# Grouped attention in two-head units without block-diagonal keys, with self-attention's value projection issued in four groups

**Trace summary.** One profiled execution on the slowest core, in us unless ns is written; L12 is line 12 of the kernel. 1 busy time (PEld: TensorE's weight loads), 2 busy tenths in 40 slices (PEclk: granted clock), 3 DMA queues, 4 the chain that ended last, 5 costly groups with the idle time before them and its releaser, 6 DMA issues. The chain is left out here.

```text
span 1623.4 us, 36665 instructions
## 1 busy us (share of the span) xinstructions
PE 1512.0 (93%) x14882; PEld 880.5 (54%) x14882; DVE 990.2 (61%) x1792; ACT 1096.3 (68%) x1655; POOL 614.5 (38%) x282
## 2 busy tenths in 40 slices
PE   4899999999999999999978777999999699999997
PEld 2455555555555555554544443444544488888885
DVE  5655555555555555655542465338870489989885
ACT  3588888888888888888860351227880277888785
POOL 1455555555555555555520240330000201146564
PEclk9899999999999999999998788999999799999999
DMA  3111111111411111111012002000010469999996
GB/s 129 46 47 43 44 47 42 46 47 41 175 47 41 46 47 41 46 47 40 28 66 104 1 1 104 0 1 1 1 52 0 173 233 322 362 320 341 334 339 176
DMA packets 35880, 163.29 MB, mean 101 GB/s; under 512 B 4481, under 2 KB 4865, under 8 KB 26369
## 3 DMA queue, kind: packets, MB, share of 16 engines
q1 hardware_dynamic: 26928, 105.63, 18.7%
q0 software_dynamic: 8784, 55.32, 10.5%
HBM read 151.49 MB, written 9.44 MB: 99 GB/s over the span
## 5 line engine op out<-in xcount | busy, mean ns | idle before, releaser
L338 ACT ACTIVATE probs<-ps 128x1024 f32<-128x1024 f32 x512 | 495.9, 1025 | 125.6 <-PE ps L467 125.6
L359 POOL TENSOR_TENSOR krstd<-kvar,neg_half 128x16 f32<-128x16 f32 x128 | 417.9, 3265 | 397.2 <-DVE kvar L374 397.2
L482 PE MATMUL ps<-probs,v 128*17 128x256 f32 x4096 | 245.7, 380 | 0.0
L441 PE MATMUL ps<-w_hi,ctx_hi 128*128 128x512 f16 x512 | 196.6, 384 | 5.3 <-DVE ctx_lo L365 2.8
L443 PE MATMUL ps<-w_hi,ctx_lo 128*128 128x512 f16 x512 | 195.2, 381 | 0.0
L442 PE MATMUL ps<-w_lo,ctx_hi 128*128 128x512 f16 x512 | 195.2, 381 | 0.0
L1379 PE MATMUL ps<-mo_blockT,mo_w_hi 128*128 128x128 f16 x992 | 167.7, 219 | 1.1 <-ACT mo_blockT L1145 1.1
L1381 PE MATMUL ps<-mo_blockT,mo_w_lo 128*128 128x128 f16 x992 | 167.7, 219 | 0.0
L1380 PE MATMUL ps<-mo_blockT,mo_w_hi 128*128 128x128 f16 x992 | 167.7, 219 | 0.0
L482 PEld LDWEIGHTS ps<-probs,v 128*17 128x17 f32 x4096 | 107.2, 97 | 103.5 <-DVE v L385 25.1
L467 PE MATMUL ps<-q,kT 64*128 64x256 f16 x2048 | 157.3, 272 | 4.9 <-ACT probs L338 4.7
(11 more groups left out here) (246 smaller groups left out, 2717.9 us busy)
## 6 DMA issues: line engine op xcount, KB each, us to landing
ctx_raw<-in_ctx SPq DMA_DIRECT2D x128, 256.0 KB, 2.6
mo_w_raw<-in_experts SPq DMA_DIRECT2D x16, 2048.0 KB, 9.0
mo_w_raw<-in_experts SPq DMA_DIRECT2D x16, 1024.0 KB, 8.8
ga_wq<-in_ffn_wq SPq DMA_DIRECT2D x1, 4096.0 KB, 16.2
ga_wo<-in_ffn_wo SPq DMA_DIRECT2D x1, 4096.0 KB, 12.5
wkv_raw<-in_xattn_wkv SPq DMA_DIRECT2D x1, 2048.0 KB, 11.4
out<-x SPq DMA_DIRECT2D x5, 256.0 KB, 6.5
x<-in_x SPq DMA_DIRECT2D x1, 1024.0 KB, 4.9
```

Of the source, the lines that this page charges most:

```text
L338: act.activation(r.probs[:, (n % 2) * GROUPS + g, :], score_ps[g % 2].rearrange("p a b -> p (a b)"), ACT.Exp, scale=XD ** -0.5).then_inc(e ...
L359: pool.tensor_tensor(r.krstd[:, :], r.kvar[:, :], m.neg_half[:, 0:SH], ALU.pow).then_inc(krstd_done, 1)
L441: pe.matmul(kv_ps, x_hi, r.w_hi[:, at], start=c == 0, stop=False)
L482: last = pe.matmul(acc[g // 2][32 * k:32 * k + VW, (g % 2) * S:(g % 2 + 1) * S], r.v[:, n % VRING, g * GH + k, :], r.probs[:, (n % 2) * GR ...
```

**Starting point.**

| what | value |
|---|---|
| profiled execution, time / span | 1625.22 us / 1623.4 us |
| mean granted clock | 0.966 of full |
| busy in the span | PE 93%, DVE 61%, ACT 68%, POOL 38% |
| self-attention: first value projection matmul, first scores, first output projection matmul, at | 892.84, 907.61, 971.85 us |
| grouped attention: first scores, first output projection matmul, at | 1096.82, 1218.34 us |
| grouped attention, PE in the 32 units: scores 128x512 / 128x256 | x64, 35.1 us / x64, 20.0 us |
| values 128x512 / 128x256 / transposes 128x128 | x64, 34.3 us / x64, 19.0 us / x192, 28.0 us |
| transposes of the rotated q and k (L943) | x96, 13.6 us |
| fill of the block-diagonal keys with zeros (L810, DVE) | x1, 6.9 us |

**Computes.**

```python
x = x + cross_attention(layernorm(x), ctx_2048)   # x: 2 x 256 x 512, context 2 x 4096 x 512
# self-attention: 16 heads of 32, causal, with a bias per head
q, k, v = (proj(layernorm(x), W, b) for W, b in ((Wq, bq), (Wk, bk), (Wv, bv)))
scores = einsum('bhqd,bhkd->bhqk', q, k) / sqrt(32)
probs = softmax(where(causal, -inf, scores) + alibi_bias)
x = x + einsum('bhqk,bhkd->bhqd', probs, v) @ Wo.T + bo
# grouped attention: 32 query heads of 64, 8 key and value heads, causal
h = rms(layernorm(x), ln_w)
q, k = rope(h @ wq, h @ wk); v = h @ wv
k, v = repeat(k, 4, axis=2), repeat(v, 4, axis=2)
scores = einsum('bqhd,bkhd->bhqk', q, k) / sqrt(64)
o = einsum('bhqk,bkhd->bqhd', softmax(where(causal, scores, -1e30)), v)
x = x + o @ wo
# then a mixture of 16 experts, top 4
```

**Change tried.** In grouped attention a unit is now two query heads of two key heads: each takes 64 rows of the array for its scores and 64 columns for its values, with plain transposed keys (`kT`); the columns of wq are reordered on the host to suit. The unit loop takes the manner of self-attention: GpSimd normalises, VectorE copies two units of three and ScalarE the third, p has three buffers and pT four, scores run one unit ahead and values three behind, and one PSUM bank takes the values. In self-attention the value projection of token tile n is issued after the scores of unit n + 1, for n = 0 to 3, and VectorE stores it one step later; `s` moves to other memory.

```diff
@@ self_block @@
+    V_BANK = [7, 5, 7, 7]
...
-            for o in range(EC):
-                dve.wait_ge(proj_in_psum, 2 * EC + o + 1)
-                dve.tensor_tensor(r.v[:, o, :], ps[:, 4 + o, :], r.bv[:, :], ALU.add).then_inc(qv_ready, 1)
+
+            def store_values(i):
+                dve.wait_ge(proj_in_psum, 2 * EC + i + 1)
+                dve.tensor_tensor(r.v[:, i, :], ps[:, V_BANK[i], :], r.bv[:, :], ALU.add).then_inc(qv_ready, 1)
...
                 if valid(n - 1):
                     invert_sums(n - 1)
+                if 0 <= n - 1 < QT:
+                    store_values(n - 1)
...
-            for i in range(QT):
-                pe.wait_ge(qv_ready, i + 1)
+            def values(i):
+                pe.wait_ge(qv_ready, EC + (i if i >= 2 else 0))
                 for c in range(EC):
-                    last = pe.matmul(ps[:, 4 + i, :], r.hT[:, c, i * P:(i + 1) * P], r.wv[:, c, :], start=c == 0, stop=c == EC - 1)
+                    last = pe.matmul(ps[:, V_BANK[i], :], r.hT[:, c, i * P:(i + 1) * P], r.wv[:, c, :], start=c == 0, stop=c == EC - 1)
                 last.then_inc(proj_in_psum, 1)
             pe.wait_ge(k_ready, EC)
-            pe.wait_ge(qv_ready, 2 * EC)
+            pe.wait_ge(qv_ready, EC)
...
+                pe.wait_ge(qv_ready, EC + QT)
...
+                if 0 <= n < QT:
+                    values(n)
...
@@ gqa_block @@
+    on_act = lambda n: n % 3 == 2
+    by_act = lambda n: sum(on_act(k) for k in range(n + 1))
+    valid = lambda n: 0 <= n < N
...
-                if c < 0:
-
-                    dst = r.roped[:, n % 2, :].rearrange("p (g e k) -> p g e k", g=FKV, e=2)
-                    for e in range(2):
-                        last = pool.tensor_tensor(dst[:, :, e, :], a.rearrange("p (g k) -> p g k", g=FKV),
-                                                  b.rearrange("p (g k) -> p g k", g=FKV), ALU.add)
-                else:
-                    last = pool.tensor_tensor(r.roped[:, n % 2, 0:E], a, b, ALU.add)
-                last.then_inc(roped, 1)
+                pool.tensor_tensor(r.roped[:, n % 2, :], a, b, ALU.add).then_inc(roped, 1)
+            for n in range(N):
+                pool.wait_ge(recip_ready, n + 1)
+                for t, (at, w) in enumerate(((0, S), (S, P))):
+                    p = r.p[:, n % 3, :, at:at + w]
+                    last = pool.tensor_tensor(p, p, spread(r.recip[:, n % 2, 2 * t:2 * t + 2], 2, w), ALU.mult)
+                last.then_inc(probs_ready, 1)
...
-            dve.memset(r.kbd[:, :], 0.0).then_inc(zeroed, 1)
...
+                for e in range(2):
+                    dve.tensor_tensor(r.s[:, n % 2, e, :], ps[:, (2 * n + e) % 3, 0:W], r.mask[:, :], ALU.add).then_inc(masked_done, 1)
+                dve.wait_ge(masked_done, 2 * n + 2)
+                dve.tensor_reduce(r.negmax[:, n % 2, 0:2], r.s[:, n % 2, :, 0:S], AX.X, ALU.max, negate=True)
+                dve.tensor_reduce(r.negmax[:, n % 2, 2:4], r.s[:, n % 2, :, S:W], AX.X, ALU.max, negate=True).then_inc(negmax_done, 1)
...
-                dve.tensor_tensor(p1, p1, spread(r.recip[:, 0:2], 2, S), ALU.mult)
-                dve.tensor_tensor(p0, p0, spread(r.recip[:, 2:4], 2, P), ALU.mult).then_inc(probs_ready, 1)
...
+                if n >= 2:
+                    dve.wait_ge(probs_ready, n - 1)
+                dve.reciprocal(r.recip[:, n % 2, :], r.sums[:, n % 2, :]).then_inc(recip_ready, 1)
+
+            def columns(n):
+                dve.wait_ge(pT_in_psum, n + 1)
+                if n >= 4:
+                    dve.wait_ge(av_done, n - 3)
+                bank = 3 + 2 * (n % 2)
+                dve.tensor_copy(r.pT[:, n % 4, :], ps[:, bank:bank + 2, :].rearrange("p a b -> p (a b)")[:, 0:2 * W]).then_inc(pT_ready, 1)
+
+            for n in range(N + 3):
+                if valid(n - 3) and not on_act(n - 3):
+                    columns(n - 3)
+                if valid(n):
+                    mask_and_max(n)
+                if valid(n - 1):
+                    invert_sums(n - 1)
...
-                    act.activation(dst[0:FD, :, 0, t * P:(t + 1) * P], src[0:FD, :, :], ACT.Copy)
-                    act.activation(dst[FD:2 * FD, :, 1, t * P:(t + 1) * P], src[FD:2 * FD, :, :], ACT.Copy).then_inc(roT_ready, 1)
-                else:
-                    act.activation(r.qT[:, c * GP:(c + 1) * GP, i * P:(i + 1) * P],
-                                   ps[:, bank, :].rearrange("p (n t) -> p n t", t=P), ACT.Copy, scale=FD ** -0.5).then_inc(roT_ready, 1)
+                to, scale = (r.kT[:, :, i * P:(i + 1) * P], 1.0) if c < 0 else (r.qT[:, c * GP:(c + 1) * GP, i * P:(i + 1) * P], FD ** -0.5)
+                act.activation(to, ps[:, 4 + n % 4, :].rearrange("p (n t) -> p n t", t=P), ACT.Copy, scale=scale).then_inc(roT_ready, 1)
...
+                    act.wait_ge(recip_ready, n - 1)
+                if n >= 3:
+                    act.wait_ge(pT_in_psum, n - 2)
+                for t, cols in enumerate((slice(0, S), slice(S, W))):
+                    for e in range(2):
+                        k = 2 * t + e
+                        last = act.activation(r.p[:, n % 3, e, cols], r.s[:, n % 2, e, cols], ACT.Exp,
+                                              bias=r.negmax[:, n % 2, k:k + 1], accum_out=r.sums[:, n % 2, k:k + 1])
                 last.then_inc(exp_done, 1)
...
+                    act.wait_ge(av_done, n - 3)
+                bank = 3 + 2 * (n % 2)
+                act.activation(r.pT[:, n % 4, :], ps[:, bank:bank + 2, :].rearrange("p a b -> p (a b)")[:, 0:2 * W], ACT.Copy).then_inc(pT_by_act, 1)
...
+                act.activation(r.oT[:, hp, b * S:(b + 1) * S], ps[:, 7, 0:S], ACT.Copy).then_inc(oT_ready, 1)
+
+            for n in range(N + 3):
+                if valid(n):
+                    exponent(n)
+                if valid(n - 2) and on_act(n - 2):
+                    columns(n - 2)
+                if valid(n - 3):
+                    store_heads(n - 3)
...
-                for k in range(FKV if c < 0 else GP):
-                    last = pe.transpose(ps[:, bank + k // 4, (k % 4) * P:(k % 4 + 1) * P], r.roped[:, n % 2, k * P:(k + 1) * P], m.ident[:, :])
+                if n >= 4:
+                    pe.wait_ge(roT_ready, n - 3)
+                for k in range(GP):
+                    last = pe.transpose(ps[:, 4 + n % 4, k * P:(k + 1) * P], r.roped[:, n % 2, k * P:(k + 1) * P], m.ident[:, :])
...
-                pe.matmul(ps[:, 2 * (n % 2), :], r.qT[:, hp, b * S + P:b * S + 2 * P], k_both, start=True, stop=True)
-                pe.matmul(ps[:, 2 * (n % 2) + 1, 0:W0].rearrange("p (e k) -> p e k", e=2), r.qT[:, hp, b * S:b * S + P],
-                          k_both.rearrange("p (e k) -> p e k", e=2)[:, :, 0:P], start=True, stop=True).then_inc(scores_done, 1)
+                    pe.wait_ge(masked_done, 2 * n - 1)
+                elif n == 1:
+                    pe.wait_ge(masked_done, 1)
+                for q0, k1, at in ((P, S, 0), (0, P, S)):
+                    for e in range(2):
+                        rows = slice(FD * e, FD * e + FD)
+                        last = pe.matmul(ps[:, (2 * n + e) % 3, at:at + k1], r.qT[rows, hp, b * S + q0:b * S + q0 + P],
+                                         r.kT[rows, hp // FG, b * S:b * S + k1], start=True, stop=True)
+                last.then_inc(scores_done, 1)
...
+                for k, (e, at) in enumerate(((0, S), (0, 0), (1, S), (1, 0), (0, P), (1, P))):
...
+                if on_act(n):
+                    pe.wait_ge(pT_by_act, by_act(n))
+                else:
+                    pe.wait_ge(pT_ready, n + 1 - by_act(n))
+                if n >= 1:
+                    pe.wait_ge(oT_ready, n)
+                for e in range(2):
+                    rows, g = slice(FD * e, FD * e + FD), 2 * (hp // FG) + e
+                    pe.matmul(ps[rows, 7, 0:S], r.v[:, 2 * b, g * FD:(g + 1) * FD], r.pT[:, n % 4, e * S:(e + 1) * S],
+                              start=True, stop=False, tile_position=(0, FD * e), skip_group_check=True)
+                for e in range(2):
+                    rows, g = slice(FD * e, FD * e + FD), 2 * (hp // FG) + e
+                    last = pe.matmul(ps[rows, 7, P:S], r.v[:, 2 * b + 1, g * FD:(g + 1) * FD], r.pT[:, n % 4, 2 * S + e * P:2 * S + (e + 1) * P],
+                                     start=False, stop=True, tile_position=(0, FD * e), skip_group_check=True)
+                last.then_inc(av_done, 1)
 
 
             scores(0)
-            scores(1)
-            for n in range(len(units)):
-                if n + 2 < len(units):
-                    scores(n + 2)
-                if n >= 1:
-                    weigh_values(n - 1)
-                transposes(n)
-            weigh_values(len(units) - 1)
-            pe.wait_ge(oT_ready, len(units))
-            pe.wait_ge(masked_done, len(units))
+            for n in range(N + 3):
+                if valid(n + 1):
+                    scores(n + 1)
```

(124 more changed lines are left out.)

**Effect.** The kernel now needs 1.5% less time.

The changed kernel takes 1603.32 us (median of 4 runs, 1598.47 to 1607.05), the kernel before in the same series 1623.14 us. The ratio is 0.9849, with a 95% interval of 0.9816 to 0.9882 (the two medians alone would give 0.9878). Its profiled execution took 1607.05 us with a span of 1605.2 us.

What follows compares the result with a forecast made beforehand. The prediction took PE to bound grouped attention's unit loop. Savings of 12 (loop), 2 (k transposes) and 7 us (value projection) sum to 21 off 1627, giving 1606 us, 8 in 10 between 1590 and 1621.

Steps and rivals of the forecast that it cites:

- PE's relief in grouped attention: Grouped attention's unit loop: bound by PE, 3.8 us a unit; paired 64-row and 64-column matmuls cut PE's share by about a third.
- The ring of the new unit loop: Grouped attention's units: DVE masks, PE scores and transposes, DVE copies in turn; 35 steps of 3.1 us, 109 us, 12 saved.
- The fear of the low clock: Grouped attention's loop: PE, waiting on DVE, falls to low clock; 132 us, kernel about 1629 us; no separate chance given.
- The smaller term of the rotated keys: Grouped attention before its units: sixteen fewer transposes of k save about 1.8 us.
- The value projection inside the loop: Self-attention's first four steps: PE-bound at 4.3 to 5.2 us, some 20 us against 13.9 plus about 13; some 7 saved.
- Nothing later gives it back: Stages after the changed ones: the 21 us saved stays whole, since each stage begins when the one before has ended.

**Why the prediction was right on the time, and where its steps were off.**

**The main cause, PE's relief in grouped attention, was right.** The prediction said that PE bound the unit loop, that half of the columns of the scores met zeros and the values used 64 columns of the array, and that two 64-row and two 64-column matmuls side by side would take about a third off. PE's work for a unit went from 3.53 to 2.46 us, 30% less (scores 1.39 to 0.86, values 1.43 to 0.80, transposes 0.71 to 0.80), and the stage from 121.5 to 106.5 us. This is the main cause of the kernel's gain, 15.0 of 18.2 us between the profiles. Two runs settle it. With each scores and values matmul issued twice and everything else of the change kept, the stage took 129.5 us and the kernel 1627.9 us, against 1627.74 before the change. With self-attention's part kept and, in grouped attention, the new matmuls in the unit loop of the kernel before, the stage took 106.3 us and the kernel 1600.3 us, a ratio of 0.9831 (0.9778 to 0.9884), as good as the whole change at 0.9849 (0.9816 to 0.9882). The Trainium skill, page "TensorEngine Tiling (Array Packing)", section "Theoretical Speedup", gives up to 2x for a dimension of 64 or less; the trace agrees with that as a bound, at 1.39 / 0.86 = 1.6 for the scores and 1.43 / 0.80 = 1.8 for the values.

**The ring of the new unit loop ran as forecast, but the gain does not need it.** The prediction took the ring of self-attention as the state to reach, with 3.1 us in each of 35 steps, 109 us and 12 saved. The steps took 2.98 us, 106.5 us in all, and 15.0 were saved, so the term was 3 us too small. But with GpSimd's normalising and VectorE's copies taken back the stage took 106.2 us, and in the old loop 106.3 us. Those two are bound by VectorE at 3.12 us a unit. From the sixth unit's scores to the last's, the new loop takes 77.3 us (1107.21 to 1184.50) and the old loop with the new matmuls 80.6 (1105.83 to 1186.38), so its steps save 3.3 us. It loses them at its ends. It needs 13.7 us from the last scores to the output projection (1184.50 to 1198.17) against 11.1 (1186.38 to 1197.53), and 15.5 us from the first scores to the sixth against 14.6, at a mean granted clock of 0.56 against 0.77. The Trainium skill, page "TensorEngine Tiling (Array Packing)", section "PSUM Bottleneck", advises to use both ScalarE and VectorE to empty PSUM, where the matmuls write, once tiling has made TensorE faster. In the changed kernel and in these two VectorE takes the scores out of PSUM and ScalarE the heads. The copies of the transposed probabilities were shared in the changed kernel, 106.5 us, and all ScalarE's in the two others, 106.2 and 106.3, where VectorE normalised instead, so sharing these copies too made no difference that these profiles show.

**The fear of the low clock was held too wide.** The rival said that PE would drop to the low clock for most of the loop, 132 us for the stage. The granted clock was 0.92 over the stage and 1.00 in the 40 us inside it, although PE waited in two steps of three. The low level was limited to the fill of the pipeline, about 14 us, and a few microseconds at its end.

**The smaller term of the rotated keys was right.** Sixteen fewer transposes were to save 1.8 us; from the start of the value projection to the first scores the stretch went from 95.9 to 94.3 us, 1.6 less. The five profiles with this part show 94.3 to 94.8 us, the two without it 95.9 and 96.1.

**The value projection inside the loop was right where it acts.** The prediction had four PE-bound steps of 4.3 to 5.2 us, 20 us in all, and 7 us saved. They took 19.2 us (895.92 to 915.07), and the same four before 13.3 (909.18 to 922.52) behind a value projection of 13.9, so 8 us were saved here. In the rest of the units 1.3 us were lost again, and from the last k store to the output projection the time went from 78.8 to 72.1 us, 6.7 less. The windows show the clock, which the prediction left out for this part. The rows are the stretch up to the sixth scores, the rest of the units, and the output projection, first before, then after:

```profile
893.00:922.50 29.50, 22.87 (x85) 12.53 (x83) 13.32 (x27) 8.14 (x33) 4.83 (x6) 0.82 0.00 0
922.50:971.80 49.30, 37.74 (x300) 25.75 (x300) 32.48 (x69) 28.23 (x109) 20.96 (x26) 0.76 0.00 1
971.80:986.00 14.20, 14.00 (x32) 6.00 (x32) 4.20 (x7) 0.00 (x0) 0.00 (x0) 1.00 0.00 0
```

```profile
893.60:915.10 21.50, 20.10 (x86) 10.41 (x86) 14.26 (x29) 8.53 (x34) 5.09 (x7) 1.00 0.00 0
915.10:965.70 50.60, 40.39 (x302) 27.42 (x301) 31.88 (x66) 28.16 (x109) 20.66 (x26) 0.68 0.01 1
965.70:982.00 16.30, 16.30 (x32) 6.92 (x32) 4.15 (x6) 0.00 (x0) 0.00 (x0) 0.85 0.00 0
```

With the projection between the scores PE held the full clock in the first stretch, and in the two behind it the clock was lower than before.

**"Nothing later gives it back" was the step that failed.** The stretch behind self-attention grew from 29.1 to 31.7 us, because its output projection began at the low clock:

```profile
L738 PE MATMUL ps<-sa_wo,sa_oT 128*128 128x512 f32 x32 | 14.0, 595 | 0.5 <-ACT sa_oT L642 0.5
```

```profile
L745 PE MATMUL ps<-sa_wo,sa_oT 128*128 128x512 f32 x32 | 16.3, 675 | 0.5 <-ACT sa_oT L646 0.5
```

The first line is the kernel before, the second the changed one: 2.3 us more for the same 32 instructions. It does not come with the change each time. Of the five profiles with the value projection in the loop, four show 31.7 or 31.8 us in that stretch, and the fifth, which came to self-attention about 4 us earlier in its span, shows 29.4 us, with its output projection at 14.0 us again:

```profile
959.10:988.50 29.40, 17.49 (x49) 9.48 (x50) 14.30 (x27) 2.56 (x8) 2.40 (x4) 0.79 0.35 143
```

What decides it in one execution stays open. With self-attention's part alone the kernel took 1620.94 us, a ratio of 0.9951 (0.9921 to 0.9982), so the part as a whole is a gain.

The sum was 12 + 2 + 7 = 21 us. Stage by stage the profiles show 15.0 + 1.6 + 6.7 - 2.6 = 20.7 us, the medians differ by 19.8, and the ratio of 0.9849 is 24.6 us off 1627. One term was 3 us low and one give-back of 2.6 us had not been seen; that they cancel, and the sum comes so near to 21, is luck. The base moved too: the prediction counted from 1627 us, and the kernel before took 1623.1 in the series of the result; 21 off that is 1602.1, against 1603.3 measured. The two profiled spans differ by 18.2 us, as the stretches ahead of self-attention and behind grouped attention, with the same code, add 2.6 us against it.

**What to carry to other kernels.**

When a stage is bound by PE and its operands fill half of the array, fix the matmuls first and alone: here a block-diagonal operand replaced by two tiles of 64 rows, and two tiles of 64 columns, gave the whole gain of the stage without a new schedule. Before a deeper pipeline is built, add up each engine's time per unit: before the change VectorE and ScalarE were busy 35.5 and 35.7 of 40 us, 3.1 us each in a unit of 3.53, so with that division of labour 3.1 was the floor of what PE's relief could reach, and the 3.3 us that the deeper loop's steps save went into its longer fill and drain. A gain in a stretch with waits should be followed to the next dense stretch, as the clock that PE brings there can take part of it back (2.3 us of the output projection here, in four profiles of five).

**What the runs showed of the hardware that was not expected.**

The time of an unchanged stage moved by more than some of the terms forecast: with one and the same code, self-attention's units took 78.8 us at a mean granted clock of 0.78 in one profile and 83.6 us at 0.69 in another, where it began 4 us earlier in the span. With the value projection inside, five profiles gave 69.7 to 72.1 us, and there the one that began 4 us earlier was the shortest. From grouped attention's output projection to the end, again with unchanged code, these two early profiles took 413.7 and 414.4 us and the five others 404.3 to 407.0; the cause is not known. A single profile is thus no measure of a change of 5 us outside the stretch that was changed.

PE held the full clock through grouped attention's units with waits of 0.3 to 0.7 us in two steps of three (clock 1.00 over 40 us, PE busy 33.9 of 40), and lost it in the pipeline's fill. In the kernel with the new matmuls in the old unit loop, it came back from an idle time of 3.29 us in the fill at the low clock, with transposes at 1.54 instead of 0.87 us:

```profile
1097.45 1.54 PE L963 MATMUL ps<-ident,ga_p 128*128 128x128 f32 x6 [3.29 <-DVE ga_p L846]
1098.92 1.65 PE L953 MATMUL ps<-ga_kT,ga_qT 64*128 64x256 f32 x8
```
